# Cross-attention on one core: one phase a head, with its 32 maximum and score tiles in one run and its PV in another

## The edit

All 8 key tiles of a head form one phase. TensorE alternates a maximum tile and a score tile, 16 of each, and then runs the whole PV of the head before. On ScalarE the 16 exps of a head come first, then the copy of the PV of the head before, the squares of V for the next head, and, once a group, the normalisation, relu and the copies of the sums (head 0) and the square root (head 1). VectorE runs both halves of its sum of three key tiles after the 16 maxima. On GpSimd the product with std moves to head 2, beside the addition of the mean.

```diff
--- before.py
+++ after.py
@@ -644,8 +644,7 @@
     HD, GH, QH, JOBS, ROWS = mx.HD, mx.GH, mx.QH, mx.JOBS, mx.ROWS
     NG = B * C // P
     KT = T // P
-    TILES = ((0, 1, 2), (3, 4, 5), (6, 7))
-    ORDER = ("SMMSMSMMSSMS", "SMMSMSMMSSMS", "SMMSMSMS")
+    TILES = (tuple(range(KT)),)
     PHASES = len(TILES)
     SCALE = float(HD) ** -0.5
     assert GH == 4 and KT == 8 and T == 2 * QH and JOBS == 2 * KT
@@ -867,20 +866,13 @@
                 for j in range(GH):
                     head = 4 * g + j
                     for p in range(PHASES):
-                        n = job = 2 * TILES[p][0]
-                        for what in ORDER[p]:
-                            if what == "S":
-                                scores(g, j, n // 2, n % 2)
-                                n += 1
-                            else:
-                                if job == 2 and j == 1 and exists(g - 1):
-                                    pe.wait_ge(sums_taken, 2 * g)
-                                if has_head(g, j + 2):
-                                    mx.max_job(pe, g, j + 2, job)
-                                job += 1
-                        if p:
-                            products(g, j, p - 1)
-                        elif j:
+                        for n in range(2 * TILES[p][0], 2 * TILES[p][-1] + 2):
+                            if n == 2 and j == 1 and exists(g - 1):
+                                pe.wait_ge(sums_taken, 2 * g)
+                            if has_head(g, j + 2):
+                                mx.max_job(pe, g, j + 2, n)
+                            scores(g, j, n // 2, n % 2)
+                        if j:
                             products(g, j - 1, PHASES - 1)
                         elif exists(g - 1):
                             products(g - 1, GH - 1, PHASES - 1)
@@ -950,7 +942,6 @@
                 act.activation(table[:, :], ones[:, 0:1], ACT.Exp).then_inc(table_back, 1)
 
             square_v(0, 0)
-            square_v(0, 1)
 
             def body(g):
                 for j in range(GH):
@@ -963,17 +954,15 @@
                             take_pv(g, j - 1)
                         if p == 0 and not j and exists(g - 1):
                             take_pv(g - 1, GH - 1)
-                        if p == 1 and j and has_head(g, j + 1):
+                        if p == 0 and has_head(g, j + 1):
                             square_v(g, j + 1)
-                        if p == 2 and j == 3 and has_head(g, j + 2):
-                            square_v(g, j + 2)
-                        if p == 1 and j == 0 and exists(g - 2):
+                        if j == 0 and exists(g - 2):
                             normalise(g - 2)
                             relu(g - 2)
-                        if p == 2 and j == 0 and exists(g - 2):
+                        if j == 0 and exists(g - 1):
+                            take_sums(g - 1)
+                        if j == 1 and exists(g - 2):
                             root(g - 2)
-                        if p == 2 and j == 0 and exists(g - 1):
-                            take_sums(g - 1)
 
             over_groups(act, body)
             take_pv(LAST, GH - 1)
@@ -1055,8 +1044,8 @@
                                 mx.take_max(dve, g, j + 2, n)
                             if p == PHASES - 1:
                                 mx.take_rows(dve, g, j + 2)
-                        if p:
-                            add_first(g, j, p - 1)
+                        for half in range(2):
+                            add_first(g, j, half)
                         if is_last(g) and j > LATE and p == 0:
                             add_late(j - 1)
                         if j == 2 and p == 0 and exists(g - 1):
@@ -1143,9 +1132,8 @@
                         total(g, j - 1)
                     if j == 0 and exists(g - 2):
                         variance(g - 2)
-                    if j == 1 and exists(g - 2):
+                    if j == 2 and exists(g - 2):
                         times_std(g - 2)
-                    if j == 2 and exists(g - 2):
                         plus_mean(g - 2)
                     if j == 3 and exists(g - 1):
                         divide(g - 1)
```

## The computation

```python
q = jnp.einsum('oc,bct->bot', Wq, x) + bq[None, :, None]        # x, kv: (8, 512, 1024)
k = jnp.einsum('oc,bct->bot', Wk, kv) + bk[None, :, None]
v = jnp.einsum('oc,bct->bot', Wv, kv) + bv[None, :, None]
q = q.reshape(bs, h, d, t1).transpose(0, 1, 3, 2)               # h = 16 heads, d = 32
k = k.reshape(bs, h, d, -1)
v = v.reshape(bs, h, d, -1).transpose(0, 1, 3, 2)
attn = jnp.einsum('bhqd,bhdk->bhqk', q * scale, k)
attn = jnp.where(kv_mask[:, :, None, :], attn, -jnp.inf)
attn = jax.nn.softmax(attn, axis=-1)
mean = jnp.einsum('bhqk,bhkd->bhqd', attn, v)
ex2 = jnp.einsum('bhqk,bhkd->bhqd', attn, v * v)
std = jnp.sqrt(jax.nn.relu(ex2 - mean * mean))
mean = mean.transpose(0, 1, 3, 2).reshape(bs, c, t1)
std = std.transpose(0, 1, 3, 2).reshape(bs, c, t1)
xn = _masked_instance_norm(x, mask)
out = (xn * std + mean) * mask.astype(x.dtype)
```

## Where the time went without the edit

| | |
|---|---|
| time, median of 3 | 2646.74 us (2645.29 to 2649.22) |
| profiled execution | 2647.44 us |
| its span | 2645.7 us |
| mean granted clock of TensorE | 0.992 |
| PE busy | 2579.3 us (97%) |
| VectorE busy | 2128.5 us (80%) |
| GpSimd busy | 1863.0 us (70%) |
| ScalarE busy | 1692.3 us (64%) |
| a steady stretch of 62 us: PE, DVE, ACT, POOL busy | 62.00, 54.94, 46.05, 57.32 us |

### One profiled run, no edit

How to read it: one execution, slowest core, us unless ns; L and a number is a source line. 1 busy time by engine, 2 the same in 40 slices (tenths; PEclk the granted TensorE clock), 3 DMA queues, 4 the chain that set the end, 5 groups by cost and what they waited for, 6 DMA issues and landing times.

```text
span 2645.7 us, 46907 instructions
## 1 busy us (share of the span) xinstructions
PE 2579.3 (97%) x11008; PEld 1447.2 (55%) x11008; DVE 2128.5 (80%) x3336; ACT 1692.3 (64%) x2983; POOL 1863.0 (70%) x791
## 2 busy tenths in 40 slices
PE   7999999989999999999999999999999999999994
PEld 5888888755454544445454444545444444454441
DVE  6555555568888888888888888888888888888885
ACT  4333333236777777777777777777777777777775
POOL 1000000027899999999999999999999999999992
PEclk9999999989999999999999999999999999999997
DMA  6666666632333333333343333333333333433332
GB/s 249 231 230 228 225 224 226 209 98 74 90 98 103 104 99 104 98 97 97 103 104 106 102 99 97 97 104 104 101 101 100 101 99 97 105 102 97 97 83 73
DMA packets 220422, 327.75 MB, mean 124 GB/s; under 512 B 90400, under 2 KB 140576, under 8 KB 220384
## 3 DMA queue, kind: packets, MB, share of 16 engines
q1 hardware_dynamic: 220384, 327.29, 42.3%
HBM read 190.58 MB, written 101.97 MB: 111 GB/s over the span
## 4 chain that ended last, share of the span: by engine, by line
PE 76%; issue 1%; DMA 1%; ACT 0%; DVE 0%; POOL 0%; SPq 0%; POOLq 0%; ACTq 0%; DVEq 0%
PE pv L848 35%; PE score L836 21%; PE qk_max L139 18%; PE qk_max L862 2%; DMA recip<-recip_rows 0%; DMA recip_rows<-recip_m 0%; POOL sq L1118 0%; DMA v_sb_<-v_rows 0%; POOL mean_ L1117 0%; SPq L128 0%; DVE maxima L149 0%; POOLq L656 0%; SPq L787 0%; ACT sq L945 0%; DMA recip_mask<-mask_rows 0%
## 5 line engine op out<-in xcount | busy, mean ns | idle before, releaser
L149 DVE TENSOR_REDUCE maxima<-qk_max 128x1 f32<-128x512 f32 x2048 | 1260.9, 683 | 209.4 <-PE qk_max L139 209.2
L915 ACT ACTIVATE probs<-score 128x512 f32<-128x512 f32 x2048 | 1110.5, 597 | 450.3 <-PE score L836 399.2
L848 PE MATMUL pv<-probs,vv_sb 128*64 128x512 f32 x4096 | 963.3, 602 | 0.0
L1100 POOL TENSOR_TENSOR last<-last,probs 128x1024 f32<-128x1024 f32 x378 | 899.2, 2379 | 32.4
L836 PE MATMUL score<-q_sb,k_sb 99*128 99x512 f32 x2048 | 813.7, 418 | 11.2 <-PEq L209 6.7
L1096 POOL TENSOR_TENSOR last<-probs 128x1024 f32<-128x1024 f32 x126 | 299.2, 2375 | 678.7 <-ACT probs L915 678.7
L139 PE MATMUL qk_max<-k_sb,q_sb 97*128 97x512 f32 x2048 | 713.0, 399 | 2.3 <-DMA k_sb<-mask_bias_rows 2.3
L836 PEld LDWEIGHTS score<-q_sb,k_sb 99*128 99x128 f32 x2048 | 387.1, 189 | 407.0 <-issue 289.4
L848 PEld LDWEIGHTS pv<-probs,vv_sb 128*64 128x64 f32 x4096 | 259.9, 136 | 500.9 <-issue 419.9
L1000 DVE TENSOR_REDUCE first<-probs 128x512 f32<-128x1536 f32 x256 | 485.6, 1897 | 2.3 <-ACT probs L915 2.3
L139 PEld LDWEIGHTS qk_max<-k_sb,q_sb 97*128 97x128 f32 x2048 | 389.2, 190 | 99.4 <-issue 13.6
(11 more groups left out here) (73 smaller groups left out, 1680.5 us busy)
## 6 DMA issues: line engine op xcount, KB each, us to landing
q_sb<-q_hi SPq DMA_DIRECT2D x256, 128.0 KB
k_sb<-k_hi SPq DMA_DIRECT2D x256, 128.0 KB
raw<-x SPq DMA_DIRECT2D x32, 512.0 KB, 6.5
raw<-kv SPq DMA_DIRECT2D x32, 512.0 KB, 3.3
q_hi<-out_hi SPq DMA_DIRECT2D x32, 512.0 KB, 2.7
q_lo<-out_lo SPq DMA_DIRECT2D x32, 512.0 KB, 4.0
k_hi<-out_hi SPq DMA_DIRECT2D x32, 512.0 KB, 2.7
k_lo<-out_lo SPq DMA_DIRECT2D x32, 512.0 KB, 3.5
```

Source lines behind the costliest of these rows:

```text
L149: dve.tensor_reduce(self.maxima[:, at:at + 1], self.qk_max[:, (n // 2 + 1) % 2, n % 2, :], AX_X, ALU.max).then_inc(self.max_taken, 1)
L848: mm = pe.matmul(pv[64 * half:64 * half + 64, :], vv_sb[:, j, kt, :], probs[:, j % 2, kt, cols], start=(kt == 0), stop=(kt == KT - 1))
L915: act.activation(probs[:, j % 2, kt, cols], score[:, bank_of(i), :], ACT.Exp, scale=SCALE).then_inc(probs_ready, 1)
L1100: pool.tensor_tensor(last5[:, :], last5[:, :], probs[:, j % 2, kt, :], ALU.add).then_inc(last_added, 1)
```

## Timing with the edit

Change in run time: +9.2%.

The changed kernel takes 2891.08 us (median of 4 runs, 2889.86 to 2892.36) against 2646.66 us before: 1.0922 times as long, 95% interval 1.0907 to 1.0937. The profiled execution has a span of 2890.6 us and a mean granted clock of TensorE of 0.944, against 2645.7 us and 0.992.

A forecast was written before the change was run, and what follows sets the result against it. TensorE bounds the kernel before; the change makes it wait for ScalarE. A group gains 4 x 0.65 + 1.0 + 3.8 = 7.4 us, 31 groups 229, the last about 10: 2646.7 + 239 = 2886; predicted 2885 us, 8 in 10 between 2815 and 2960.

The forecast's parts named there:

- Root behind the end of PV, +3.8 us a group: After head 1, the root with two table loads stands before the exps: 2 x 1.28 + 1.07 + 0.2 = 3.8 us.
- Normalise, relu and copies of the sums ahead of the exps, +1.0 us a group: After head 0 these (3 x 1.07) precede the exps; TensorE's sums, some 2.2 us, are hidden behind them: +1.0.
- +0.65 us in every steady head: Last score waits for exp 13, 8.6 us into the phase against TensorE's 7.3; a head takes 16.05 us, not 15.40.
- the three terms written for it, 0.12, 0.49 and 0.73: Copy of PV and two squares of V before the first exp, given as about 1.25 us after the first tile.
- The pitch: A head's 16 exps in one run, 0.556 us apart, against 0.46 us for a max and a score tile.
- VectorE's total of work a head, about 14.5 us: VectorE and GpSimd, about 14.5 us of work a head, stay under the 16 us head.
- The granted clock: Longer waits of TensorE may lower its clock, so the upper side of the range is wider; no time given.
- Two changes between tiles and PV less, 0.66 us a head: Two of three changes per head go, about 0.33 us each; rival: only these count, 84 us less, 2562 us; faster 0.04.
- The wait for exps that the forecast described: End of each head's tiles: with three score banks TensorE's last score waits for exp 13, 8.6 us into the phase.
- The last group, +10 us: Last group's heads without max tiles become bound by exps, adding about 10 us.

## Afterwards

### Why the prediction's time was right, and where its sum was not

The main cause of the 244.4 us is the order of work on ScalarE. With one phase a head, a group's normalise, relu and root, with two table loads, stand behind the copy of PV, so they can't start before PV ends; the exps for which TensorE waits stand behind them. Put ahead of the copy, where ScalarE sits idle for 5.6 to 6.4 us in each head, the same instructions cost nothing, and the kernel took 2666.6 us instead of 2891.1: 224.5 us, 92% of the loss. The 69 us that the lower clock costs, below, are part of it: the clock falls behind the waits which that order makes.

- **Root behind the end of PV, +3.8 us a group: right.** TensorE started 7 tiles of that head and then stood still for 3.84 us. With the root alone moved away the kernel took 2725.5 us, 165.5 less, of which some 16 us came from the clock behind the wait for the sums. The Trainium skill, "ScalarE: Activation LUTs", section "What ACT_TABLE_LOAD costs", puts a table load at about 1283 ns and adds a drain of about 1380 ns for every switch of set. The trace agrees on the load (1.28 us each) and shows no such drain: the root begins 0.01 us after its load ends, and the whole piece is 3.77 us from its first load to the first exp. By the page's total the piece would be 2.8 us longer, an estimate from its 1380 ns twice.
- **Normalise, relu and copies of the sums ahead of the exps, +1.0 us a group: right in kind.** They delay the exps by 3.0 us in the head of the sums (3 x 1.07 = 3.2 were forecast), and they also hold up the third maximum tile, which waits until the sums have left its bank: 1.5 us. That head grew by 2.4 us, where 1.0 and the 0.65 of every head were forecast; 0.95 of it is the clock's. Moving normalise and relu as well brought 2725.5 down to 2666.6 us, another 59.
- **+0.65 us in every steady head: mis-sized, and the last wait was another.** The forecast was 16.05 us a head, set by a run of exps 0.556 us apart that starts 1.25 us into the head. The heads without extra work took 15.62 and 15.66, against 15.72 and 15.41 in the same places before. The start was right: 1.23 us, though the three terms written for it, 0.12, 0.49 and 0.73, add up to 1.34. The pitch was not: 0.556 was read from six exps with gaps between them (ScalarE was busy for 3.25 of their 3.38 us), while in one run of 16 the engine does them every 0.50 us. With 0.50 the forecast's own sum gives about 15.4 us (an estimate: 12 x 0.056 = 0.67 less), below what was measured. The weight loads of score tiles do wait for exps in the middle of the run, 0.19 us at a time, but what sets its end is VectorE: 16 reductions of maxima, 0.604 us each, with four banks, so that the last maximum tile starts when the 12th ends. With the squares of V ahead of the copy of PV too the exps began 0.45 us sooner, one head in four became 0.12 us shorter, and the kernel took 2663.0 us, 3.6 less; with reductions that also read half the columns only it took 2580.9 us, 82 less again. The prediction had looked at VectorE's total of work a head, about 14.5 us, and not at its pace inside the phase.
- **The granted clock: named, not put into the sum.** After TensorE had stood still for 3.84 or 1.5 us, the clock fell to 1.2 GHz for about 3.5 us, and tiles came every 0.42 us. With matmuls that nobody reads in the two waits, and ScalarE as late as ever, the clock stayed at 1.00 and the kernel took 2822.5 us: the clock costs 69 us, 2.2 to 2.6 a group.
- **The sum came out by errors that cancel, which is luck.** For the two plain heads of a group 1.3 us were forecast and 0.15 measured; for the other two 6.1 forecast and 7.4 or 7.9 measured in turn, in which the 2.2 or 2.6 us of the clock are contained. So a group lost 7.54 or 8.0 us, where 7.4 were forecast. Against that the first two groups have no root and lose less: up to the sums of the last group 229 us were forecast and 227 measured. The last group was forecast at +10 and measured at +18. In all that gives 2885 us forecast and 2891 measured.
- **Two changes between tiles and PV less, 0.66 us a head: right, and hidden.** With the small work moved and the reductions halved a group takes 61.35 us against 63.91 before, 0.64 less a head. In the changed kernel the waits for reductions and exps eat this gain. The wait for exps that the forecast described is next behind VectorE: in that same kernel one head of four ended with it, and took 15.25 us instead of 14.75.
- **The last group, +10 us: right in kind, too small.** Its last two heads have no maximum tiles, and TensorE waits for their exps. From the sums of its first head to its own sums the kernel before takes 48.1 us (2563.42 to 2611.53) and the changed one 66.3 (2790.36 to 2856.62): +18.2, and in it are one more wait for a root, 4.8 us, and one for the sums, 1.4. With normalise, relu, root and squares moved this stretch takes 57.8 us (2565.12 to 2622.93): 9.7 of the 11.9 us by which that kernel's profiled execution (2659.3 us) is behind the one of before.

That ScalarE works through its instructions in order is what makes the small work count. The Trainium skill, "PSUM — Partial Sum Buffer", section "Engine vs sequencer instructions", says of ScalarE, VectorE and GpSimd that their queues are strictly first in, first out; the trace agrees, as the root stayed behind the copy of PV in spite of 6.3 us of idle time just before it.

### What to carry to other kernels

When phases are merged, look on every engine at what stands between the instruction that waits for the end of the long block and the first one that the next block needs: whatever stands there is on the critical path, however idle the engine is, and often moving it a few lines ahead of the wait makes it free. Then compare the pace of every engine that feeds or drains the merged phase with TensorE's pace inside it: over a group of the kernel before VectorE was idle for 11% of the time (busy 56.8 of 63.9 us), over the run of tiles it was nearly 30% too slow (0.604 us for a reduction against 0.47 for the pair of tiles that brings it one), and buffers for four tiles of sixteen don't bridge that. Read a pitch only from instructions that did not wait for their input.

### What the runs showed of the hardware that was not expected

- TensorE's clock can fall to 1.2 GHz behind a wait of only 1.5 us: behind such a wait it was at 0.51 for 3.4 us. It isn't certain to. In the changed kernel it fell behind all 30 of these waits; with the root moved ahead of the copy of PV the same 30 waits stayed, and behind 17 of them the clock was at 1.00. What decides between them was not settled.
- Matmuls that nobody reads, put into the waits, made the kernel 2.4% faster (2891.1 to 2822.5 us).
- Half the columns do not halve a reduction's time: one of 512 columns takes 0.681 us, one of 256 takes 0.425. A table load on ScalarE takes 1.28 us, with no gap before the function that needs it.
